# Conditioned linear attention on one core: instruction order in the opening, between the batches, around the second key maximum and in the last stretch

**Profiler page.** The page is one execution under the profiler, slowest core; times in us unless marked ns, Lnnn a source line. Parts: engine busy times, 40 slices in busy tenths (PEclk is TensorE's granted clock), DMA queues, the critical chain, the costliest instruction groups (busy, mean ns, idle before and its releaser), DMA issues.

```text
span 494.0 us, 7309 instructions
## 1 busy us (share of the span) xinstructions
PE 465.8 (94%) x2478; PEld 372.7 (75%) x2478; DVE 363.2 (74%) x865; ACT 262.6 (53%) x485; POOL 133.3 (27%) x148
## 2 busy tenths in 40 slices
PE   4998999998899989999999999998899999899886
PEld 2686876885688768778888888887678867788774
DVE  5889876775888766879677568667998538788742
ACT  5333332321787323347556556656979634487782
POOL 0013311120200000104223333223310135665765
PEclk9998999999999999999999999999999999899999
DMA  7965210112132210110203212121221003033443
GB/s 264 356 211 178 100 44 6 44 49 95 47 124 86 86 39 5 44 42 1 86 23 128 85 45 86 44 85 66 106 87 64 1 1 95 13 128 129 162 137 128
DMA packets 23093, 43.50 MB, mean 88 GB/s; under 512 B 1992, under 2 KB 2064, under 8 KB 23056
## 3 DMA queue, kind: packets, MB, share of 16 engines
q1 hardware_dynamic: 21968, 40.93, 24.7%
q10 hardware_dynamic: 1088, 2.10, 1.1%
HBM read 34.64 MB, written 8.39 MB: 87 GB/s over the span
## 4 chain that ended last, share of the span: by engine, by line
PE 81%; DVE 8%; ACT 5%; issue 3%; DMA 1%; POOL 1%; POOLq 0%; ACTq 0%; DVEq 0%
PE ps L1148 21%; PE ps L1150 21%; PE ps L1149 21%; PE ps L1153 8%; PE ps L1316 4%; ACT ps L407 2%; PE ps L1241 1%; DMA y<-in_L_cond_Wk_dram 1%; PE ps L1194 1%; DVE qs L759 1%; PE ps L1294 1%; PE ps L1213 1%; DVE qmax L764 1%; ACT kf L395 1%; DVE th L913 1%
## 5 line engine op out<-in xcount | busy, mean ns | idle before, releaser
L574 POOL TENSOR_TENSOR qs<-qs,qmax 128x512 f32<-128x512 f32 x32 | 35.9, 1120 | 198.4 <-DVE qmax L764 198.4
L1148 PE MATMUL ps<-wk_hi,zT_hi 128*128 128x512 f32 x128 | 54.3, 424 | 1.7 <-DVE kf L745 1.7
L1148 PE MATMUL ps<-ek_hi,zm_hi 128*128 128x512 f32 x128 | 50.9, 397 | 2.9 <-DVE ek_lo L800 2.1
L1148 PE MATMUL ps<-wq_hi,zT_hi 128*128 128x512 f32 x128 | 52.3, 409 | 0.3 <-DVE qs L759 0.3
L306 ACT ACTIVATE zT_hi<-ps 128x512 fp32r<-128x512 f32 x32 | 19.1, 596 | 63.0 <-PE ps L1153 63.0
L1149 PE MATMUL ps<-wk_lo,zT_hi 128*128 128x512 f32 x128 | 51.0, 399 | 0.0
L1150 PE MATMUL ps<-wk_hi,zT_lo 128*128 128x512 f32 x128 | 51.0, 399 | 0.0
L1150 PE MATMUL ps<-wq_hi,zT_lo 128*128 128x512 f32 x128 | 50.6, 395 | 0.0
L1149 PE MATMUL ps<-wq_lo,zT_hi 128*128 128x512 f32 x128 | 50.5, 395 | 0.0
L1150 PE MATMUL ps<-ek_hi,zm_lo 128*128 128x512 f32 x128 | 49.9, 390 | 0.0
L1149 PE MATMUL ps<-ek_lo,zm_hi 128*128 128x512 f32 x128 | 49.9, 390 | 0.0
(11 more groups left out here) (224 smaller groups left out, 1160.6 us busy)
## 6 DMA issues: line engine op xcount, KB each, us to landing
x_in<-in_x_dram SPq DMA_DIRECT2D x32, 512.0 KB, 3.5
res<-in_x_dram SPq DMA_DIRECT2D x32, 256.0 KB, 2.8
out_dram<-res SPq DMA_DIRECT2D x32, 256.0 KB, 2.0
y<-in_L_cond_Wk_dram ACTq DMA_DIRECT2D x2, 512.0 KB, 6.1
kf<-in_L_cond_Wq_dram ACTq DMA_DIRECT2D x1, 1024.0 KB, 8.7
eq<-in_L_cond_W_out_dram SPq DMA_DIRECT2D x1, 1024.0 KB, 9.1
wv_mod<-in_L_cond_Wv_dram SPq DMA_DIRECT2D x1, 1024.0 KB, 11.3
eq<-in_L_cond_W_emb_dram SPq DMA_DIRECT2D x4, 256.0 KB, 4.5
```

The costliest lines, as they stand in the source:

```text
L574: pool.tensor_tensor(q_heads, q_heads, qmax[:].unsqueeze(2).broadcast_to([P, H, DH]), ALU.subtract).then_inc(s["q_shift"], 1)
L1148: pe.matmul(o, a[0], bb[0], start=start, stop=False)
```

**Starting point.**

- time, median of 3 runs: 496.35 us (495.67 to 497.09)
- profiled execution: its own time, its span: 495.8 us, 494.0 us
- TensorE matmul busy: 465.8 us (94%)
- VectorE, ScalarE, GpSimd busy: 363.2, 262.6, 133.3 us
- chain that ended last: PE 81%, DVE 8%, ACT 5%, issue 3%

**Computes.**

```python
xn = _ln(x, ln_w, ln_b)
q = xn @ Wq + bq
k = xn @ Wk + bk + (1.0 - src_mask) * -1000000.0
q = softmax(q.reshape(b, t, h, dh), axis=-1)
k = softmax(k.reshape(b, t, h, dh), axis=1)
v = ((xn @ Wv + bv) * src_mask).reshape(b, t, h, dh)
att = einsum('bnhd,bnhl->bhdl', k, v)
y = einsum('bnhd,bhdl->bnhl', q, att).reshape(b, t, d)
emb_out = (silu(emb) @ W_emb + b_emb)[:, None, :]
scale, shift = split(emb_out, 2, axis=2)
hh = _ln(y, ln2_w, ln2_b) * (1.0 + scale) + shift
return x + silu(hh) @ W_out + b_out
```

**Modification.** Opening: VectorE sums key tile 1 before the query bias, and makes the low part of z tile 2 after it; the first key product does the eight matmuls with the high part of z first and the four with the low part last, and waits for the low part only before those. Between the batches: the finish of the first x chunk of batch 1 (tiles 0 and 1) is done in two pieces inside the first state's steps, tile 0 is normalised there, and it is turned right behind the last g product, ahead of the sum of exponentials. In the second batch's loop the first four normalisations of x go ahead of the turned query's copy. Around the second key maximum: its turn goes behind the output product of tile 10, and the turn of y 12 goes ahead of the spread of the maximum. In the last stretch: the turn of y 18 goes behind the output product of tile 15 and the y products 22 and 23, VectorE's order follows, and the last y chunk of four tiles is split into two of two.

```diff
@@ -49,7 +49,7 @@
 
 
     XC = [[(0, 2), (2, 6), (6, 10), (10, 14), (14, 16)]] * 2
-    YC = [[(0, 4), (4, 8), (8, 12), (12, 14), (14, 16)], [(0, 2), (2, 4), (4, 6), (6, 9), (9, 12), (12, 16)]]
+    YC = [[(0, 4), (4, 8), (8, 12), (12, 14), (14, 16)], [(0, 2), (2, 4), (4, 6), (6, 9), (9, 12), (12, 14), (14, 16)]]
 
     HT = 12
 
@@ -485,12 +485,13 @@
             def next_tokens(n):
                 if n == 1:
                     exp_q(0, T - 1)
+                if n == T - 1:
+                    normalise_x(1, 0)
 
             state_steps(0, next_tokens)
+            zT_high(1, 0)
             sums_out(0)
-            normalise_x(1, 0)
             normalise_x(1, 1)
-            zT_high(1, 0)
 
 
             turned_q(0)
@@ -505,11 +506,13 @@
                     h_high(t - 5)
                 if t:
                     exp_q(1, t - 1)
+                if t < NT:
+                    normalise_x(1, t + 2)
                 if t >= 2:
                     turned_q_in_place(t - 2)
                 if t == T - 1:
                     normalise_y(HT)
-                if t + 2 < T:
+                if NT <= t < T - 2:
                     normalise_x(1, t + 2)
                 if t >= NT:
                     scale_shift(t - NT)
@@ -963,14 +966,14 @@
             dve.wait_ge(s["bk_ok"], 1)
             dve.wait_ge(s["pen_ok"], 1)
             k_tile(0, 0)
-            zT_low(0, 2)
+            k_tile(0, 1)
             dve.wait_ge(s["bq_in"], 16)
             dve.wait_ge(s["bq_ps"], 1)
             dve.tensor_tensor(bq_all[:], bq_all[:], ps[:, YB + 1, :], ALU.add).then_inc(s["bq_ok"], 1)
             dve.wait_ge(s["bq_ok"], 1)
+            zT_low(0, 2)
             q_add(0, 0)
             q_top(0, 0)
-            k_tile(0, 1)
             dve.tensor_tensor(lnb_w[:], cols[:, LNB:LNB + NB], cols[:, LNW:LNW + NB], ALU.subtract).then_inc(s["lnbw_ok"], 1)
             x_part(0, 0)
             q_add(0, 1)
@@ -1037,11 +1040,12 @@
                 if n in (11, 13, 15):
                     x_tile_stats(1, n - 11)
                     x_tile_stats(1, n - 10)
+                if n in (12, 14):
+                    x_finish(1, 0, (n - 12, n - 11))
 
             state_steps(0, next_tokens)
-            x_finish(1, 0)
+            zT_low(1, 0)
             x_finish(1, 1)
-            zT_low(1, 0)
             x_masked(1, 0)
             x_masked(1, 1)
             att_blocks(0)
@@ -1117,16 +1121,18 @@
             y_tile(T + 4)
             silu(T)
             y_tile(T + 5)
+            y_raw(T + 4)
             silu(T + 1)
-            y_raw(T + 4)
             y_raw(T + 5)
             y_moments(T + 5)
             y_tile(T + 6)
+            y_tile(T + 7)
+            out_tile(HT + 3)
             y_raw(T + 6)
-            y_tile(T + 7)
             y_raw(T + 7)
             for m in range(T, 2 * T):
-                out_tile(m - 1)
+                if m > T:
+                    out_tile(m - 1)
                 if m + 2 < 2 * T:
                     silu(m + 2)
 
@@ -1164,14 +1170,22 @@
 
             def product_k(b, n):
                 m = T * b + n
+                if m == 0:
+
+                    pe.wait_ge(s["zT_hi_ok"], 1)
+                    for f in range(NB):
+                        pe.wait_ge(s["wk_lo_ok"], f + 1)
+                        for w in (wk_hi, wk_lo):
+                            pe.matmul(ps[:, KB, :], zT_hi[:, 0, f, :], w[:, f, :], start=(f == 0 and w is wk_hi), stop=False)
+                    pe.wait_ge(s["zT_lo_ok"], 1)
+                    for f in range(NB):
+                        last = pe.matmul(ps[:, KB, :], zT_lo[:, 0, f, :], wk_hi[:, f, :], start=False, stop=(f == NB - 1))
                 pe.wait_ge(s["zT_lo_ok"], m + 1)
                 if m >= 2:
                     pe.wait_ge(s["k_sum"], m if m > 2 else 1)
                 if b and n == 0:
                     pe.wait_ge(s["gT_a"], 1)
-                for f in range(NB):
-                    if m == 0:
-                        pe.wait_ge(s["wk_lo_ok"], f + 1)
+                for f in range(NB if m else 0):
                     last = split_product(ps[:, OB if m == 1 else KB, :], (zT_hi[:, n % 2, f, :], zT_lo[:, n % 2, f, :]),
                                          (wk_hi[:, f, :], wk_lo[:, f, :]), f == 0, f == NB - 1)
                 last.then_inc(s["k_ps"], 1)
@@ -1400,12 +1414,12 @@
             pe.wait_ge(s["ones_ok"], 1)
             for n in range(T):
                 product_g(0, n)
+            turn_z(1, 0)
             sum_exponentials()
             pe.wait_ge(s["pick_ok"], 1)
             condition_columns()
             products_att(0)
             turn_q(0)
-            turn_z(1, 0)
 
             for t in range(T):
                 if t + 1 < T:
@@ -1422,14 +1436,13 @@
                 product_y(t)
                 if t >= 4:
                     turn_y(t - 4)
-                if t == T - 1:
-                    turn_kmax(1)
                 if t >= 5:
                     product_out(t - 5)
 
+            turn_kmax(1)
+            turn_y(HT)
             spread_kmax(1)
             product_q(1, T - 1)
-            turn_y(HT)
             product_out(HT - 1)
             turn_y(HT + 1)
             for n in range(T):
@@ -1453,10 +1466,10 @@
             turn_y(T + 1)
             product_y(T + 4)
             product_y(T + 5)
-            turn_y(T + 2)
             product_out(HT + 3)
             product_y(T + 6)
             product_y(T + 7)
+            turn_y(T + 2)
             for m in range(T, 2 * T):
                 product_out(m)
                 if m + 3 < 2 * T:
```

**Effect.** Change in run time: -2.4%.

| | before | after |
|---|---|---|
| time, median of 4 runs | 496.01 us (494.97 to 497.09) | 484.33 us (483.57 to 484.99) |
| ratio | | 0.9764, 95% interval 0.9735 to 0.9793 |
| profiled execution: its own time, its span | 495.8, 494.0 us | 484.99, 483.2 us |
| TensorE matmul busy | 465.8 us | 464.2 us |
| VectorE, ScalarE, GpSimd busy | 363.2, 262.6, 133.3 us | 363.3, 263.1, 132.8 us |

The engines do the same work; TensorE stands idle less.

The account below looks back on a forecast made before the run. TensorE was taken to bound nearly the whole run (465.8 us busy of 494.0), so only its idle or lowered-clock time could pay. Gains of 2.0 + 1.5 + 0.8 + 1.0 + 3.8 = 9.1 us gave 487.2 us, range 484.0 to 491.0.

Parts of the forecast that it names:

- The last stretch: Output product 15 and two y products ahead of the waiting turn remove 3.19 us and the lowered clock: 3.8 us net.
- nothing for the split: Last y chunk split into two pairs: about 2.8 us more VectorE steps, two tiles normalised sooner; no gain counted.
- this shortfall: Last stretch: later tiles' statistics, root and normalisation may come too late for the earlier TensorE; called the likeliest shortfall.
- The opening: VectorE freed early: waits of 1.31 and 0.70 us mostly go, with part of about 0.9 us clock loss; 2.0 us.
- The seam between the batches: Turn of z(1,0) ahead of the exponential sums: the 1.50 us wait goes, finish pieces fit VectorE's slack; 1.5 us.
- The second batch's loop: Earlier normalisation in the second batch's loop takes 1.0 us of waits; 0.8 us counted.
- The second key maximum: Output product 10 fills the 1.56 us wait; chain starts about 1.2 us later, part may return; 1.0 us counted.
- The clock: Lowered clock partly recovered: part of about 0.9 us in the opening, 1.2 to 1.7 us in the last stretch.
- The sum of 9.1 us: Whole kernel: opening 2.0, seam 1.5, loop 0.8, key maximum 1.0 and last stretch 3.8 us, giving 487.2 us.

**Why the prediction was right, and which of its terms were wrong.**

The main cause of the 11.7 us is that TensorE, which is busy 94% of the span, waits less in the last stretch, and there two things share the gain: the output product of tile 15 and the y products 22 and 23 fill a wait of 3.19 us, and the split of the last y chunk of four tiles into two pairs removes a wait of 2.43 us. With the last stretch alone changed the kernel took 489.1 us against 495.5, over half of the gain.

**The last stretch (forecast 3.8 us; 5.4 in the profiles).** The forecast was the 3.19 us wait and 1.2 us of lowered clock behind it, less 0.6, and nothing for the split chunk. The step that failed is that nothing for the split. I set small work added to VectorE against two tiles normalised sooner, and did not follow what waits for the chunk: with four tiles in it, the normalisation of tile 28 stands behind the statistics and the root of tile 31, and TensorE turned 28 only after 2.43 us of idling. The kernel before (start, us, engine):

```profile
469.43 0.16 DVE L690 SCALAR_TENSOR_TENSOR y_shift<-ps,y_r 128x4 f32<-128x4 f32 x1
...
469.62 0.81 ACT L395 ACTIVATE kf<-kf,y_shift,y_r 128x512 f32<-128x512 f32 x1 [2.04 <-DVE y_shift L690]
...
470.49 0.66 PE L1153 MATMUL ps<-ident,kf 128*128 128x128 f32 x4 [2.43 <-ACT kf L395]
```

Both parts were taken back one at a time. Time from the first y product to the end of the last residual, less what a fall of the clock cost where rows show one (by how much later TensorE's matmuls start behind it than in a profile without the fall):

| | whole last chunk | split |
|---|---|---|
| old order | 86.23 - 1.5 = 84.7 us | 82.43 us |
| new order | 84.31 - 1.2 = 83.1 us | 80.87 us |

(The first cell is the kernel before; the one with only VectorE's opening changed, which has the same last stretch, gave 86.27 - 1.5 = 84.8.)

The split gives 2.3 us in the old order and 2.2 in the new, which is the wait that it removes (2.43 less 0.27, and 2.42 less 0.28); the order gives 1.6 with either chunk, and 1.5 more in an execution in which the clock would have fallen. The two do not depend on each other. The order gives less than its 3.19 us because a wait of 1.55 us appears ahead of the turn of y 20, and I had set 0.6 for that. In the kernel after it is ScalarE that comes late (start, us, engine):

```profile
422.52 0.68 DVE L922 TENSOR_TENSOR res<-ps,res 128x512 f32<-128x512 f32 x1
...
423.11 1.27 DVE L661 BATCH_NORM_STATS2 yst_raw<-kf 128x6 f32<-128x512 f32 x2
...
424.31 0.67 DVE L916 SCALAR_TENSOR_TENSOR th<-th,ps 128x512 f32<-128x512 f32 x1
...
425.01 0.63 ACT L306 ACTIVATE wk_hi<-th 128x512 fp32r<-128x512 f32 x1 [2.56 <-DVE th L916]
...
425.55 1.46 ACT L407 ACTIVATE ps<-ps,ab 128x128 f32<-128x128 f32 x4
...
427.54 0.80 ACT L395 ACTIVATE kf<-kf,y_shift,y_r 128x512 f32<-128x512 f32 x1
```

The silu of tile 18 on VectorE stands behind a residual and two statistics, as it did in the old order; ScalarE takes its high part, then scales and shifts tile 19, and only then normalises tile 20, although that tile's shift was there at 424.8 us. With the old order put back, in an execution whose last stretch begins at the same 399.8 us, this silu starts at 425.88 us and the turn of y 19 at 425.63; in the new order they start at 424.31 and 422.50. So TensorE came forward by 3.1 us and the chain that feeds it by 1.6. The forecast named this shortfall, and had its size too small.

**The opening (forecast 2.0 us).** VectorE's two moves cut one wait from 1.31 to 0.15 us. The forecast that the 0.70 us wait behind it would mostly go failed: it is 0.69 or 0.70 in every profile, with either order. The moves alone gave 494.7 us against 496.15, with a 95% interval of 0.3 to 3.1 us for the gain. The two profiles differ by 2.09 us at the first state product: 1.18 is the wait with the work around it, 1.45 is a fall of the clock that the profiled execution of before had behind its two waits, and 0.54 went the other way, since the second key product started later in the profile after (15.94 against 15.40 us). In the other profiles it starts anywhere from 14.75 to 16.02 us, in either order, and in step with the second matmul of the first key product, which follows the first by 0.40 to 1.22 us; what sets that is open. Of the first key product's new order, eight matmuls first and four last, no gain can be read: from its second matmul to the second key product it takes 2.56 us or more in both orders.

**The seam between the batches, where the next batch's first tile is normalised and turned earlier (forecast 1.5 us).** Right: TensorE's 1.50 us wait is gone and the stretch from the first state product to the next batch's first key product is 1.48 us shorter. The two finish pieces inside the state steps made no wait. Neither this part nor the loop was changed alone; both gains are read from the profiles, and the five kernels that hold them agree within 0.05 us.

**The second batch's loop, where normalisations of x come earlier (forecast 0.8 us).** The stretch from the first to the last key product is 1.39 us shorter. Two listed waits of 0.49 us went, and I took less than their sum. Between the turns of z that they delayed, a round of the loop fell from 8.44 to 7.79 us and from 8.52 to 7.81: each wait was worth 0.65 to 0.71 us. The ends of matmuls in the rows are modelled, so a listed wait can come out too short; the distance of starts does not depend on them.

**The second key maximum, whose turn goes behind the output product of tile 10 to fill a wait of 1.56 us (forecast 1.0 us).** This term was wrong: with the old order put back and all else changed, the kernel took 484.20 us against 484.33. The filled wait came back as others. Counted from the last key product, the second state's first product starts 1.14 us earlier, but the last quarter of its first tile and its second tile wait for VectorE, whose chain moved by only 0.35 us: the low part of the second exponentials ends at 348.45 us in the new order and 347.95 in the old, in executions where the last key product started 0.85 us apart. Most of that chain is two long instructions:

```profile
343.76 1.80 DVE L916 SCALAR_TENSOR_TENSOR th<-th,u 128x512 f32<-128x512 f32 x1
...
346.68 1.77 DVE L803 TENSOR_TENSOR ek_lo<-kf,ek_hi 128x512 fp32r<-128x512 f32 x1
...
343.52 1.49 POOL L590 TENSOR_TENSOR res<-res,bo_all 128x512 f32<-128x512 f32 x1
...
346.30 1.60 POOL L586 TENSOR_TENSOR zT_lo<-th,zT_hi 128x512 fp32r<-128x512 f32 x1 [1.29 <-ACT zT_hi L306]
```

Both VectorE instructions have two operands in SBUF, begin while GpSimd works and take 1.8 us, against 0.68 for the same operations elsewhere; the old order has the same two long instructions. On top, the new order makes two waits (0.96 and 1.33 us) close together, and in two of three profiled executions the clock fell behind them; in the five with the old order (0.15 to 0.18 and 1.3) it never did. From the last key product to the first y product of the last stretch the old order takes 69.4 us in all five, the new one 69.05 where the clock held and 69.95 and 70.06 where it fell: 0.35 us won without the fall, 0.5 to 0.7 lost with it.

**The clock (forecast: part of 0.9 us in the opening, 1.2 to 1.7 in the last stretch).** Right in direction, but booked as certain. The same wait of 3.2 us ahead of y 18 was followed by the lower level in two profiled executions (1.5 us each) and not in a third. The mean granted clock of 26 executions of the kernel before was 0.991, of the four of the changed kernel 0.998, and of five of the changed kernel with the old order around the key maximum 1.000.

**The end (not forecast).** The span ends 1.15 us sooner behind the last residual (2.51 against 3.66 us). In the three profiles with the whole last chunk this is 3.66 to 3.69 us, in the five with the split one 2.46 to 2.53. Most of it lies behind the last store: in the kernel before neither an engine nor a DMA is busy in the last 1.6 us of the span, in the kernel after in the last 0.8. What in the chunk decides this is open.

The sum of 9.1 us came out 2.6 us low. In the two profiles the span shrank by 10.8 us, 1.7 more than the sum: the last stretch gave 1.6 more, the end 1.15 and the loop 0.6, against 1.7 less around the key maximum, where 1.0 was forecast and 0.67 lost. The other 0.9 us is which executions were profiled: 484.99 us is the slowest of four after the change, 495.8 near the median before. That the sum came this close is in part luck: what was left out (the split 2.2 us, the end 1.15) and what was counted and not there (the key maximum 1.0) have opposite signs, and the median lies 0.33 us above the lower end of the stated range, 484.0.

**What to carry to other kernels.**

Where an engine is busy over nine tenths of the span, list every one of its waits with what ends it, and follow each back to the instruction that the releaser itself stood behind; a chunk of statistics holds back its first tile until its last one is there, so the last chunk before the end should be small. A filled wait counts only as far as the slower chain behind it moves forward as well: ask who is needed next and whether that engine's stream moved. When the instruction that waits goes behind work that is ready, look where the next waits come to stand: two that come close together can cost more through the clock than the move gives. Count what a move gives without the clock, and the clock as a chance on top.

**What the runs showed of the hardware.**

Eight profiled executions of these kernels, by place and order, and how many of them went to the lower level of TensorE's clock right behind the wait:

| TensorE waited | clock fell behind it | later start of the matmuls behind the fall |
|---|---|---|
| 1.3 and 0.7 us, opening, old order | 2 of 3 | 1.45 us |
| 0.15 and 0.7 us, opening, new order | 0 of 5 | |
| 0.95 and 1.33 us, second state, new key maximum order | 2 of 3 | 1.36 and 1.45 us, of which 0.9 and 1.0 are left at the next y product |
| 0.15 and 1.3 us, second state, old order | 0 of 5 | |
| 3.2 us, turn of y 18 | 2 of 3 | 1.5 us |
| 2.4 us, turn of y 28 | 1 of 3 | 1.2 to 1.4 us |
| 1.55 us, turn of y 20 | 0 of 5 | |
| 1.50 us, seam, old order | 0 of 3 | |
| 1.56 to 1.58 us, turn of the key maximum, old order | 0 of 5 | |

The same instructions with the same waits do either, so one profile can't tell what a wait costs through the clock; the spread of a kernel's times is a sign of it (484.3 to 484.4 us in three executions at a mean clock of 0.999 or more, 486.4 to 487.4 in three at 0.995 to 0.996, for the changed kernel with the opening and the key maximum as before). Three to five executions a place are too few to put a figure on the chance. At the lower level the matmuls of 512 columns start 0.43 us apart, at the upper 0.23 us. The Trainium skill, "TensorE: Matmul & The Clock Gate", section "Wait — 56ns, not 53.3ns?", gives 426.7 ns cold and 215.7 ns warm for 512 columns; the first agrees with the rows here, the second is lower than the 0.23 us measured, and for the fp32r products of this kernel the measured figure holds.

A VectorE instruction with two f32 operands of 128x512 in SBUF took 0.67 to 0.75 us alone, and 0.87 to 1.83 us when it began while a GpSimd instruction of 128x512 was running. In all 64 such cases of the eight profiles it ended 0.54 to 0.56 us behind the end of the GpSimd instruction, as if its work began only then. Where GpSimd began after it, it took 0.67 to 0.74 us, and VectorE instructions with one of the two operands in PSUM took 0.67 to 0.75 us beside GpSimd, in all of over 300 cases. The Trainium skill, "GPSIMD Engine Reference", section "1. Specifications", says that GpSimd's SBUF interfaces are shared with VectorE, with contention when the VectorE instruction has two SBUF inputs. The rows of the kernel after at 343.76 and 346.68 us, 1.80 and 1.77 us long, agree.
